# Attention on one core: row sums from the exponential instead of matmuls with ones, and a new order of the preparation work

**Profile.** The page is one execution under the profiler, slowest core; times in us unless marked ns, Lnnn a source line. Parts: engine busy times, 40 slices in busy tenths (PEclk is TensorE's granted clock), DMA queues, the critical chain, the costliest instruction groups (busy, mean ns, idle before and its releaser), DMA issues. The chain is left out here.

```text
span 2741.8 us, 93584 instructions
## 1 busy us (share of the span) xinstructions
PE 2408.7 (88%) x37584; PEld 1488.3 (54%) x37584; DVE 1770.1 (65%) x5444; ACT 1655.9 (60%) x3262; POOL 456.0 (17%) x458
## 2 busy tenths in 40 slices
PE   4889899898739999999976879999999999999955
PEld 3666666666513333333322227777777777777731
DVE  3666666666556888888842237777777776777722
ACT  3777777777536666666641226666666666666610
POOL 4122221111001121212221001111111111111100
PEclk8999999999959999999995789999999999999976
DMA  5322232222210111111118872334343333333369
GB/s 110 98 79 80 76 89 71 64 70 72 64 46 33 39 61 55 62 58 43 46 54 180 232 181 79 103 97 107 97 107 97 104 99 98 102 98 107 90 200 338
DMA packets 349358, 266.40 MB, mean 97 GB/s; under 512 B 102898, under 2 KB 312435, under 8 KB 347315
## 3 DMA queue, kind: packets, MB, share of 16 engines
q1 hardware_dynamic: 337362, 235.46, 30.8%
q0 software_dynamic: 2880, 16.78, 2.6%
q10 hardware_dynamic: 8704, 8.39, 0.9%
HBM read 147.50 MB, written 113.11 MB: 95 GB/s over the span
## 5 line engine op out<-in xcount | busy, mean ns | idle before, releaser
L1523 DVE COPY wf<-ps_w 128x512 f32<-128x512 f32 x1024 | 659.0, 686 | 272.0 <-PE ps_w L1417 266.8
L1488 ACT COPY wf<-ps_w 128x512 f32<-128x512 f32 x1024 | 572.3, 592 | 333.5 <-PE ps_w L1414 333.4
L1434 PE MATMUL ps_y<-wf,u_w 128*32 128x128 f32 x16384 | 554.1, 276 | 0.2 <-issue 0.2
L697 PE MATMUL ps_f<-h_sb,w2t 128*128 128x512 f32 x1024 | 513.1, 621 | 20.1 <-ACT h_sb L763 20.1
L1434 PEld LDWEIGHTS ps_y<-wf,u_w 128*32 128x32 f32 x16384 | 417.8, 110 | 54.2 <-issue 1.2
L763 ACT ACTIVATE h_sb<-ps_h 128x512 f32<-128x512 f32 x512 | 278.7, 594 | 157.4 <-PE ps_h L690 157.4
L1414 PE MATMUL ps_w<-v_w,mst 54*128 54x128 bf16 x4096 | 331.2, 219 | 6.9 <-ACT wf L1488 1.3
L1417 PE MATMUL ps_w<-v_w,mst 51*128 51x128 bf16 x4096 | 331.2, 219 | 0.0
L407 ACT ACTIVATE a_prob<-a_neg,a_nmax 128x308 f32<-128x308 f32 x512 | 285.5, 558 | 63.6 <-DVE a_nmax L460 63.5
L1414 PEld LDWEIGHTS ps_w<-v_w,mst 54*128 54x128 bf16 x4096 | 230.5, 95 | 142.2 <-ACT wf L1488 96.0
L401 ACT COPY a_prob_t<-a_ps_t 128x384 f32<-128x384 f32 x512 | 241.4, 472 | 94.6 <-PE a_ps_t L325 94.6
(11 more groups left out here) (206 smaller groups left out, 3010.9 us busy)
## 6 DMA issues: line engine op xcount, KB each, us to landing
prod_d<-y_sb SPq DMA_DIRECT2D x128, 256.0 KB, 2.2
sig_d<-spec SPq DMA_DIRECT2D x16, 1024.0 KB, 11.1
a_sig<-sig_d SPq DMA_DIRECT2D x64, 256.0 KB, 3.4
y_t<-prod_d SPq DMA_DIRECT2D x256, 64.0 KB, 2.8
inv_d<-g_sb SPq DMA_DIRECT2D x128, 128.0 KB, 2.8
g_in<-inv_d SPq DMA_DIRECT2D x16, 1024.0 KB, 7.4
a_v_win<-v_d SPq DMA_DIRECT2D x256, 55.0 KB
a_x_tok<-in_x POOLq DMA_DIRECT2D x32, 256.0 KB, 4.0
```

Source lines behind the costliest of these rows:

```text
L697: pe.matmul(ps_o[h][:, :], w2t[:, c, :], h_sb[u % 4][:, :], start=(c == 0), stop=(c == CHUNKS - 1)).then_inc(h_used, 1)
L1434: mm = pe.matmul(ps_y[q][32 * j:32 * j + 32, (s % 4) * 128:(s % 4 + 1) * 128], by, wf[u % 2][:, col:col + 2, :], start=(c == 0), stop=(c = ...
L1488: nc.scalar.copy(wf[u % 2][:, 0:128, EG * g:EG * g + EG], bank(n, 0)[:, :].rearrange("p (e c) -> p c e", e=EG)).then_inc(p_copied, 1)
L1523: dve.tensor_copy(wf[u % 2][:, 128:256, EG * g:EG * g + EG], bank(n, 1)[:, :].rearrange("p (e c) -> p c e", e=EG)).then_inc(q_copied, 1)
```

**Timings so far.**

| what (attention phase unless noted) | number |
|---|---|
| profiled execution / its span | 2743.54 us / 2741.8 us |
| TensorE busy over the whole span | 2408.7 us (88%) |
| VectorE, ScalarE, GpSimd busy | 65%, 60%, 17% |
| exponential, ScalarE, 128x308, L407 | 512 of 558 ns |
| put, ScalarE, 128x384, L401 | 512 of 472 ns |
| turn, TensorE transposes, L325 | 1536, 241.8 us busy together |
| weigh, TensorE, L336 | 3072, 113.3 us busy together |
| row sums, TensorE, L341 | 3072, 110.4 us busy together |
| reciprocal 128x128, VectorE, L465 | 128 of 952 ns |
| bias add to a_res, GpSimd 128x128, L260 | 128 of 455 ns, idle before them 529.3 us for the a_res transfers |
| TensorE, 200 to 700 us | 88.2 to 91.5% busy in each 100 us, granted clock 0.97 to 1.00 |
| ScalarE, 200 to 700 us | 74.4 to 77.0% busy in each 100 us |

**Task.**

```python
def _gn(v, G=32, eps=1e-5):
    ...
    return ((g - m) / jnp.sqrt(s + eps)).reshape(v.shape)

qkv = x @ w_qkv + b_qkv
...
scores = jnp.einsum('bxyhd,bxiyjhd->bxyhij', q, kn)
...
scores = scores + jnp.transpose(bias, (1, 2, 0, 3, 4))
attn = jax.nn.softmax(scores.reshape(B, H, W, nh, k * k), axis=-1)
attn = attn.reshape(B, H, W, nh, k, k)
out = jnp.einsum('bxyhij,bxiyjhd->bxyhd', attn, vn)
out = out.reshape(B, H, W, C) @ w_proj + b_proj
...
x = x + _L0_conv_ref(_gn(x), ...)
```

**Patch.** ScalarE's exponential gives the row sums of each head by its accumulator output (four columns per tile), VectorE inverts these four columns, and GpSimd spreads them over the 32 channels of a head (widen). TensorE turns the result with the last head as a fourth block, and VectorE, not ScalarE, copies that last head with the fourth block out of PSUM (put_last). The 24 matmuls with ones and the 128x128 reciprocal are gone. Each tile has one preparation item (a chunk of x with two transfers in the first three groups of tiles), six q, k, v projections are done before the loop as before but in another order, x has eight buffers and its first eight chunks are asked for at once, and the setup is split so that the transposes of x start with the identity alone. The diff, cut to its core:

```diff
@@ -50,25 +50,18 @@
     band_d = nc.dram_tensor("band_d", [3 * HEADS, TC, NR, KC], F32, kind="Internal").ap()
     v_d = nc.dram_tensor("v_d", [2, TOK, C], F32, kind="Internal").ap()
 
-    PRE = [("x", X) for X in range(ROWS)] + [("g", 0)] + [(w, X) for X in range(2) for w in "qkv"]
+    PRE = [("x", X) for X in range(ROWS)] + [("g", 0), ("k", 0), ("q", 0), ("k", 1), ("v", 0), ("v", 1), ("q", 1)]
 
     def items(T):
         G, tc = T // ACROSS, T % ACROSS
-        if G == 0:
-            plan = [("q", 2), ("k", 2), ("v", 2), ("q", 3), ("k", 3), ("v", 3), ("q", 4), ("k", 4), ("v", 4), ("x", 8), ("x", 9)]
-            return plan[3 * tc:3 * tc + 3]
-        plan = []
-        if G + 4 < CHUNKS:
-            plan += [[(w, G + 4)] for w in "qkv"]
-        else:
-            plan += [[], [], []]
-        if G < 4:
-            plan += [[("x", 8 + 2 * G), ("x", 9 + 2 * G)] + ([("g", 1)] if G == 3 else [])]
-        elif G + 12 < CHUNKS:
-            plan += [[("x", G + 12)] + ([("g", (G + 12) // ROWS)] if (G + 13) % ROWS == 0 else [])]
-        else:
-            plan += [[]]
-        return plan[tc]
+        if tc < 3:
+            return [("vqk"[tc], G + 2)] if G + 2 < CHUNKS else []
+        if G < 3:
+            return [("x", ROWS + 2 * G), ("x", ROWS + 2 * G + 1)]
+        X = G + ROWS + 3
+        if X >= CHUNKS:
+            return []
+        return [("x", X)] + ([("g", X // ROWS)] if X % ROWS == ROWS - 1 else [])
 
     ALL = PRE + [it for T in range(TILES) for it in items(T)]
     ORDER = {it: n for n, it in enumerate(ALL)}
...
-        prob_t = ring(sb, "prob_t", 2, [128, HEADS, PARTS * 128])
+        prob_t = ring(sb, "prob_t", 2, [128, (HEADS * PARTS + 1) * 128])
         v_win = ring(sb, "v_win", 3, [128, PARTS, C])
         nmax, pause = sb("nmax", [128, HEADS]), sb("pause", [1, HEADS + 1])
-        rs, o_t = sb("rs", [128, C]), sb("o_t", [128, C])
+        sums, rs, o_t = ring(sb, "sums", 2, [128, HEADS]), sb("rs", [128, HEADS]), sb("o_t", [128, C])
+        rs_w = ring(sb, "rs_w", 2, [128, C])
         res, y_sb = ring(sb, "res", 3, [128, C]), ring(sb, "y", 2, [128, C])
...
+        def head_t(p, g, c):
+
+            at = (g * PARTS + c) * 128
+            return prob_t[p][:, at:at + 128]
 
...
@@ -208,14 +210,15 @@
                 if T >= 4:
                     sp.wait_ge(y_done, T - 3)
                     sp.dma_start(tile_rows(out_d, T - 4), y_sb[T % 2][:, :]).then_inc(stored[T % 2], 16)
-                if T < TILES:
-                    window(T)
-                    load_res(T)
                 if 1 <= T <= TILES:
                     for w, X in items(T - 1):
                         if w == "v":
                             store_v(X)
+                if T < TILES:
+                    window(T)
+                    load_res(T)
                 if T == 0:
+                    sp.wait_ge(cleared, 2)
                     load_bias(1, 1)
                 if T == 6:
...
             def normalise(X):
                 xs, b = xt[image(X) % 2][:, cols(X)], image(X)
-                pool.wait_ge(gn_done, b + 1)
+                pool.wait_ge(gn_stats, 3 * b + 3)
                 pool.tensor_scalar(xs, xs, gm[b % 2][:, :], gr[b % 2][:, :], ALU.subtract, ALU.mult).then_inc(normed, 1)
 
             def more_x(X):
-                if X < CHUNKS:
-                    pool.wait_ge(turned, X - 3)
+
+                if X % 2 == 1 and X < CHUNKS:
+                    pool.wait_ge(turned, X - 7)
+                    load_x(X - 1)
                     load_x(X)
 
+            def widen(T):
+                pool.wait_ge(inverted, T + 1)
+                if T >= 2:
+                    pool.wait_ge(p_turned, HEADS * (T - 1))
+                pool.tensor_copy(rs_w[T % 2][:, :].rearrange("p (h d) -> p h d", h=HEADS),
+                                 rs[:, :].rearrange("p (h a) -> p h a", a=1).to_broadcast([128, HEADS, HD])).then_inc(widened, 1)
+
             pool.memset(fill[:, :], NEG).then_inc(cleared, 1)
-            for X in range(4):
+            for X in range(ROWS):
                 load_x(X)
-            pool.memset(ones[:, :], 1.0).then_inc(cleared, 1)
-            pool.memset(bias[:, :, :, :].rearrange("p n h k -> p (n h k)"), NEG).then_inc(cleared, 1)
+            pool.memset(bias[:, 3:9, :, :].rearrange("p n h k -> p (n h k)"), NEG).then_inc(cleared, 1)
             for p in range(2):
                 for h in range(HEADS):
                     pool.memset(prob[p][h][:, KEYS:], 0.0).then_inc(cleared, 1)
-            for X in range(4, 12):
+            for X in range(ROWS, 2 * ROWS):
                 more_x(X)
-            for X in range(4):
-                normalise(X)
-            pool.wait_ge(set_up, 5)
-            for T in range(TILES):
-                if T == 0:
-                    normalise(4)
-                if T % ACROSS == 2 and T // ACROSS + 5 < CHUNKS:
-                    normalise(T // ACROSS + 5)
-                pool.wait_ge(res_loaded[T % 3], 16 * (T // 3) + 16)
-                pool.tensor_tensor(res[T % 3][:, :], res[T % 3][:, :], bp[:, :], ALU.add).then_inc(res_done, 1)
-                for w, X in items(T):
-                    if w == "x":
-                        more_x(X + 4)
+            normalise(2)
+            pool.wait_ge(set_up, 8)
+            for T in range(TILES + 1):
+                if T < TILES:
+                    if T % ACROSS == 1 and T // ACROSS + 3 < CHUNKS:
+                        normalise(T // ACROSS + 3)
+                    pool.wait_ge(res_loaded[T % 3], 16 * (T // 3) + 16)
+                    pool.tensor_tensor(res[T % 3][:, :], res[T % 3][:, :], bp[:, :], ALU.add).then_inc(res_done, 1)
+                if T >= 1:
+                    widen(T - 1)
+                if T < TILES:
+                    for w, X in items(T):
+                        if w == "x":
+                            more_x(X + 8)
...
+                    pe.wait_ge(gn_stats, 3 * X + 2)
                     pe.matmul(to[:, 1:2], group[:, :], gv[:, 1:2], start=True, stop=True).then_inc(gn_averaged, 1)
                 else:
-                    pe.wait_ge(normed, X + 1)
+                    if X < 2:
+                        pe.wait_ge(set_up, X + 6)
+                    else:
+                        pe.wait_ge(normed, X - 1)
                     xs = xt[image(X) % 2][:, cols(X)]
                     if w == "v":
...
@@ -304,8 +319,8 @@
                 if T >= 1:
                     pe.wait_ge(shifted, HEADS * T)
                 else:
-                    pe.wait_ge(by_act, done_act(len(PRE) - 1))
-                    pe.wait_ge(by_dve, done_dve(len(PRE) - 1))
+                    pe.wait_ge(by_act, ROWS)
+                    pe.wait_ge(gn_sd, 1)
                 t = T % NT
                 r0, c0 = top(tr), left(tc)
                 for n, (q, k) in enumerate(((qh, kh), (qh, kl), (ql, kh))):
@@ -317,42 +332,49 @@
                             mm.then_inc(scored, 1)
 
             def turn(T, h):
-                n = HEADS * T + h
-                pe.wait_ge(expd, n + 1)
-                if n >= 2:
-                    pe.wait_ge(pt_done, n - 1)
+                pe.wait_ge(expd, HEADS * T + h + 1)
+                if h >= 2:
+                    pe.wait_ge(pt_done, 3 * T + h - 1)
+                elif T == 0:
+                    pe.wait_ge(by_act, ROWS + 1 + h)
+                elif h == 0:
+                    pe.wait_ge(pt_done, 3 * T)
+                else:
+                    pe.wait_ge(last_put, T)
                 for c in range(PARTS):
                     mm = pe.transpose(ps_t[h % 2][:, c * 128:(c + 1) * 128], prob[T % 2][h][:, c * KP:c * KP + 128], ident[:, :])
+                if h == 3:
+                    pe.wait_ge(widened, T + 1)
+                    mm = pe.transpose(ps_t[h % 2][:, PARTS * 128:], rs_w[T % 2][:, :], ident[:, :])
                 mm.then_inc(p_turned, 1)
 
             def weigh(T):
-                pe.wait_ge(pt_done, HEADS * T + HEADS)
+                pe.wait_ge(pt_done, 3 * T + 3)
+                pe.wait_ge(last_put, T + 1)
                 pe.wait_ge(v_in[T % 3], 48 * (T // 3) + 48)
                 if T >= 1:
                     pe.wait_ge(y_done, T)
                 for c in range(PARTS):
                     n = min(KP, KEYS - c * KP)
                     for g in range(HEADS):
-                        pe.matmul(ps_o[g * HD:(g + 1) * HD, 0:128], v_win[T % 3][0:n, c, g * HD:(g + 1) * HD],
-                                  prob_t[T % 2][0:n, g, c * 128:(c + 1) * 128], start=(c == 0), stop=(c == PARTS - 1))
-                for c in range(PARTS):
-                    n = min(KP, KEYS - c * KP)
-                    for g in range(HEADS):
-                        mm = pe.matmul(ps_o[g * HD:(g + 1) * HD, 128:256], ones[0:n, :],
-                                       prob_t[T % 2][0:n, g, c * 128:(c + 1) * 128], start=(c == 0), stop=(c == PARTS - 1))
```

(155 more changed lines are left out.)

**Effect.** The edit cost 10.6% of the run time.

The changed kernel took 3033.24 us (median of 4 runs, 3028.97 to 3040.72) against 2745.57 us before: a ratio of 1.1056, with a 95% interval of 1.1021 to 1.1091.

The account below looks back on a forecast made before the run. TensorE was taken as nearly full before, but a closed loop of waits as setting the changed tile at 7.55 us. Old time 2745 + 266 loop - 10 setup + 10 clock gave about 3010 us, range 2920 to 3090.

Parts of the forecast that it names:

- The saving by busy time: Attention loop: matmuls with ones leave TensorE, one transpose comes; by busy time alone a tile shrinks from 5.46 to about 4.6 us.
- The loop of waits: Attention loop: each step from scores to next scores waits for the one before; about 7.55 us per tile, 266 us more.
- A link of the loop: SyncE's request for tile T's rows waits for the total of tile T-3; that total ends about 2.35 us after the scores' start.
- The clock: TensorE, idle about half of each tile, may be granted a lower clock at times; 10 us added.
- the spreading with its hand-over: GpSimd's widen of the row sums after the bias add, before the last transpose: about 0.55 us per tile.
- The setup: Before the loop: x chunks asked for at once and scaling off their path bring the first scores some 10 us earlier.
- The strongest way to the other side: Attention loop: transfer lands in time, wait for widen is covered; tile about 4.7 us, kernel about 2640 us; faster: chance 0.07.

**Why the prediction was right.**

The main cause of the outcome, 3033 us against 2745.6, is a wait of TensorE of 2.35 us in almost every tile, for the row sums that GpSimd spreads over the channels. It arises because in GpSimd's program the spreading stands behind a bias add which waits for a transfer from HBM, and that transfer is asked for only after the tile's scores. With the spreading put ahead of the add and nothing else touched, the kernel took 2596.7 us; with a wait for that add alone put into the kernel before, 3185.6 us.

- **The saving by busy time** was put at a tile of about 4.6 us in place of 5.46, and then set aside as not what would be seen. With the spreading put ahead of the add the tile is 4.32 us, with TensorE and ScalarE both 95% busy from 100 to 550 us. The saving was there and was read rightly in kind, a little too small; the loop hid it.
- **The loop of waits** was put at 7.55 us per tile: the total (the add that finishes an earlier tile and frees its row buffer), the request for new rows, their transfer, the bias add, the spreading, the last transpose, the weighing of the values, the next scores. Measured: 7.66 us on average, and 7.06 us in a tile that ran at the full clock throughout. The steps of that tile against the terms, forecast in brackets: the total ends 2.19 us after the scores' start (2.35), the bias add starts 3.07 us later (3.07), add and spreading take 0.75 to the transpose (1.01), the transpose 0.25 (0.25), and from the weighing to the next scores it is 0.80 (0.86).
- **A link of the loop that was only half right**: the prediction had the request wait for the total that frees its buffer. The request has a second wait: in SyncE's program it stands behind the three requests of the tile's value window, which take 2.23 us to issue and start once the weighing is done. In the tile at full clock the total ended at 520.46 and the request went out only at 520.73, when those requests had been issued. Over tiles 12 to 123 the total ended last in 60 tiles and the window's requests in 52. With four buffers in place of three the kernel still took 2992.9 us; with the request also moved ahead of the window's it took 2616.3 us. The sum hardly changed, because in the tile at full clock both waits end within 0.3 us of each other, but mending this link alone gained 40 us in place of 417. The kernel before could have shown the second wait, as its three requests for the window ended at 404.23 us, 0.09 us before the total:

```profile
402.01 2.22 SPq L197 DMA_DIRECT2D a_v_win<-v_d  x3
```

- **The clock** was given 10 us in all, from a TensorE that idles about half of each tile. Neither holds well: TensorE was busy 68% of the time from 100 to 900 us, the granted clock was 0.84 there against 0.98 before, and the average tile is 0.60 us longer than the ones at full clock, 76 us over 127 tiles. How much of the 0.60 us is the clock's alone wasn't separated. The total, the spreading with its hand-over and the weighing were counted 0.48 us too long together, which made up for it, so that 7.55 and 7.66 us agree in part by chance.
- **The setup** was to bring the first scores 10 us earlier; they came 7.2 us earlier (32.3 against 39.5 us).
- **What was not forecast**: the stage at the end of the kernel, which the change doesn't touch, took 111.1 us from its first request (for the tile g_in) to the end, against 100.7 us before. It took 110 to 115 us in the three other kernels that hold the change, and 100.9 us in the kernel before with the added wait. Its transfers landed later: the median from request to landing was 8.9 to 9.6 us in the four kernels with the change, and 7.4 and 7.6 us in the two without. Why they did stays open.

The strongest way to the other side, that the transfer would land in time, is what the kernel does when the rows are asked for earlier. As the change was written, it didn't.

**What to carry to other kernels.**

An instruction that waits for long before it starts, and that nobody waits for, costs nothing until something urgent is put behind it on the same engine: 4.1 us per tile of harmless idle time of GpSimd in the kernel before (529.3 us ahead of 128 adds) turned into a price of 3.34 us per tile. Before work is moved to an engine with room, read what its neighbours in that engine's program wait for, and follow that wait back to see whether it closes a loop over the tile. A buffer more helps little when the request itself stands behind others in an issuing engine's order (40 us here, against 417 with the request moved too); look at which of its waits ends last, and by how much.

**What the runs showed of the hardware.**

The accumulator output of ScalarE's exponential comes as an instruction of its own, 0.19 us long, which overlaps the exponential's end. These lines are from the kernel with the spreading put ahead of the add:

```profile
400.94 0.56 ACT L431 ACTIVATE a_prob<-a_neg,a_nmax 128x308 f32<-128x308 f32 x1
...
401.40 0.20 ACT L431 ACTIVATION_READ_ACCUMULATOR a_prob<-a_neg,a_nmax 128x1 f32 x1
...
401.49 0.54 ACT L431 ACTIVATE a_prob<-a_neg,a_nmax 128x308 f32<-128x308 f32 x1
```

From the exponential's start to the next instruction's it is 0.55 us, where in the kernel before an exponential that started at 400.42 was followed at 400.87, 0.45 us later. Four of them cost some 0.4 us per tile, about as much as the 0.36 us (400.06 to 400.42) that the copy taken off ScalarE had filled; ScalarE's busy time per tile was 4.13 us in the kernel before (454.1 us in 600, tiles of 5.46 us) and 4.12 us here (428.8 us in 450, tiles of 4.32 us). The reciprocal on VectorE took 952 ns for 128x128 and 173 ns for 128x4.

The transfer of 64 KB in rows of 512 bytes took 2.80 us from the start of SyncE's request to the start of the add that waits for it, in the tile at full clock. The Trainium skill, "DMA: Bandwidth & Descriptors", section "Anatomy of one DMA — SWDGE (gpsimd) path", puts the fixed cost of a DMA at about 2.0 us, most of it the confirmation that the last byte has landed; it speaks of GpSimd's path and this request is SyncE's, and no run here separates the parts.

In the changed kernel TensorE's granted clock stayed up behind some of the waits ahead of the last transpose and fell behind others, not always at once. It was 1.00 from 502.0 to 506.3 us, after a wait of 2.02 us. It was 0.50, which is 1.2 GHz, from 509.0 to 513.0 us, after one of 2.72 us. After one of 2.86 us, which ended at 524.28, the matmuls first ran at the full clock and then, from 525.7 to 528.0 us, at 0.50. After one of 3.10 us, which ended at 538.83, it was 0.50 from 539.3 to 541.0 us. The lower clock thus falls on the scores and transposes of the next tile and delays its request for rows: the total ended 3.18 us after the scores' start in the tile from 510.84 us, and 2.19 us in the one at full clock.
